# Scores ahead of the attentions in odd steps of a pipelined graph attention

**Trace summary.** One profiled execution on the slowest core, in us unless ns is written; L12 is line 12 of the kernel. 1 busy time (PEld: TensorE's weight loads), 2 busy tenths in 40 slices (PEclk: granted clock), 3 DMA queues, 4 the chain that ended last, 5 costly groups with the idle time before them and its releaser, 6 DMA issues.

```text
span 1112.8 us, 37846 instructions
## 1 busy us (share of the span) xinstructions
PE 1089.6 (98%) x12324; PEld 1023.4 (92%) x12324; DVE 1055.8 (95%) x4235; ACT 886.4 (80%) x3858; POOL 826.5 (74%) x1159
## 2 busy tenths in 40 slices
PE   6799999999999999999999999999999999999997
PEld 5789999999999999999999999999999999999996
DVE  5899999999999999999999999999999999999986
ACT  4888888887887887888788788788888878878875
POOL 5677777877877877877877777777778778778753
DMA  6377787787787777777877877877877877877763
GB/s 189 108 233 236 231 266 233 233 269 224 242 263 221 253 252 228 257 248 226 261 240 231 264 230 234 264 232 232 269 226 237 264 228 244 261 229 241 238 200 132
DMA packets 147379, 260.56 MB, mean 234 GB/s; under 512 B 16240, under 2 KB 131184, under 8 KB 147184
## 3 DMA queue, kind: packets, MB, share of 16 engines
q1 hardware_dynamic: 129328, 160.62, 45.0%
q10 hardware_dynamic: 17856, 97.53, 28.5%
HBM read 134.61 MB, written 123.47 MB: 232 GB/s over the span
## 4 chain that ended last, share of the span: by engine, by line
PE 93%; ACT 3%; DVE 2%; issue 1%; POOL 1%; DMA 0%; ACTq 0%; POOLq 0%
PE ps_turn L440 70%; PE ps_scores L491 10%; PE ps_turn L501 8%; PE ps_turn L453 5%; ACT probs L703 2%; DVE scores L861 1%; ACT qk_t L676 0%; POOL h_rows L329 0%; PE ps_scores L532 0%; DMA x_in<-in_x 0%; PE ps_turn L609 0%; PE ps_scores L453 0%; PE ps_scores L440 0%; POOL rstd L322 0%; DVE probs L923 0%
## 5 line engine op out<-in xcount | busy, mean ns | idle before, releaser
L703 ACT ACTIVATE probs<-scores,minus_max 128x128 f32<-128x128 f32 x1536 | 597.8, 394 | 108.0 <-DVE minus_max L861 108.0
L345 POOL TENSOR_TENSOR probs<-probs,factor 128x512 f32<-128x512 f32 x381 | 385.9, 1041 | 263.0 <-DVE factor L894 263.0
L861 DVE CUSTOM_DVE_ANT_0 scores<-ps_scores,adj_in 128x128 f32<-128x128 f32 x1536 | 334.5, 286 | 3.5 <-PE ps_scores L491 2.9
L703 ACT ACTIVATION_READ_ACCUMULATOR probs<-scores,minus_max 128x1 f32 x1536 | 295.1, 192 | 0.0
L879 DVE STREAM_TRANSPOSE turned<-probs 128x1536 f32<-128x1536 f32 x125 | 221.8, 1774 | 0.4 <-POOL probs L345 0.4
L870 DVE TENSOR_REDUCE max_abs<-scores 128x12 f32<-128x1536 f32 x128 | 221.7, 1732 | 0.0
L440 PE MATMUL ps_turn<-h_hi,w_k_hi 128*128 128x256 f32 x576 | 167.5, 291 | 4.8 <-DVE h_lo L848 3.2
L440 PE MATMUL ps_turn<-h_hi,w_q_hi 128*128 128x256 f32 x576 | 167.2, 290 | 4.7 <-DVE h_lo L848 4.7
L440 PE MATMUL ps_turn<-h_hi,w_q_lo 128*128 128x256 f32 x576 | 162.5, 282 | 0.0
L440 PE MATMUL ps_turn<-h_lo,w_q_hi 128*128 128x256 f32 x576 | 162.3, 282 | 0.0
L440 PE MATMUL ps_turn<-h_lo,w_k_hi 128*128 128x256 f32 x576 | 161.8, 281 | 0.0
(11 more groups left out here) (84 smaller groups left out, 2370.0 us busy)
## 6 DMA issues: line engine op xcount, KB each, us to landing
aside<-turned SPq DMA_DIRECT2D x500, 192.0 KB, 4.9
attn_t<-aside ACTq DMA_DIRECT2D x124, 768.0 KB, 5.8
x_in<-in_x SPq DMA_DIRECT2D x128, 192.0 KB, 6.5
out_rows_dram<-out_rows SPq DMA_DIRECT2D x128, 192.0 KB, 4.3
adj_in<-in_adj SPq DMA_DIRECT2D x128, 64.0 KB, 5.2
attn_t<-aside SPq DMA_DIRECT2D x1, 768.0 KB, 5.4
w_q<-in_L_gnn_Wq SPq DMA_DIRECT2D x1, 576.0 KB, 5.3
w_k<-in_L_gnn_Wk SPq DMA_DIRECT2D x1, 576.0 KB, 6.5
```

The lines of the kernel that those rows point to most:

```text
L345: nc.gpsimd.tensor_tensor(probs[:, b, of, :], probs[:, b, of, :], factor[:, b, of].unsqueeze(2).to_broadcast([128, quads, nodes]), ALU.mul ...
L703: last = nc.scalar.activation(probs[:, b, h, :], scores[:, b, h // quads, h % quads, :], ACT.Exp, scale=-1.0, bias=minus_max[:, b, h // qu ...
L861: last = nc.vector.tensor_tensor_reduce(out=scores[:, graph % 2, t, j, :], in0=ps_scores[j][:, t * nodes:(t + 1) * nodes], in1=adj_in[:, p ...
```

**Starting point.**

| | before |
|---|---|
| median of 3 runs | 1115.23 us (1115.21 to 1115.79) |
| the profiled execution's own time | 1114.65 us |
| its span | 1112.8 us |
| TensorE busy | 1089.6 us, 98% |
| weight loads of TensorE | 1023.4 us, 92% |
| VectorE busy | 1055.8 us, 95% |
| ScalarE busy | 886.4 us, 80% |
| GpSimd busy | 826.5 us, 74% |
| granted clock of TensorE, mean | 1.0 |

**Computes.**

```python
h = jnp.maximum(_layernorm(x, axis=-1), 0.0)
q = (h @ Wq.T).reshape(B, N, 12, 32)
k = (h @ Wk.T).reshape(B, N, 12, 32)
v = (h @ Wv.T + bv).reshape(B, N, 12, 32)
a = jnp.einsum('bnhd,bmhd->bhnm', q, k) * 384 ** -0.5 + adj[:, None, :, :]
a = jnp.where(jnp.all(a == 0, axis=-1)[..., None], -jnp.inf, a)
a = jnp.nan_to_num(jax.nn.softmax(a, axis=-1))
o = jnp.einsum('bhnm,bmhd->bnhd', a, v).reshape(B, N, 384)
return x + o @ Wo.T + bo
```

**Modification.** In odd steps TensorE computes the scores of graph s ahead of the two attentions, instead of behind them. On VectorE the sums of the first two banks of scores with the adjacency go ahead of the rests of the attentions, and those of the other two banks stay behind them; in even steps, which have no attentions, the order is as it was. ScalarE's order is unchanged.

```diff
             def step(s):
                 pair_ahead = there(first_of(s) + PAIR)
+                if there(s):
+                    make_scores(s)
                 if s % 2 and there(s - 5):
                     attend(s, "av0")
                     attend(s, "av1")
-                if there(s):
-                    make_scores(s)
                 if there(s + 4):
                     transpose_h(s)
                 if pair_ahead:
...
                 if there(s + 7):
                     mean(s + 7)
+                if there(s):
+                    bias_scores(s, 0)
+                    bias_scores(s, 1)
                 if s % 2 and there(s - 5):
                     rest_of_o(s - 5)
                     rest_of_o(s - 4)
                 if there(s):
-                    for j in range(quads):
-                        bias_scores(s, j)
+                    bias_scores(s, 2)
+                    bias_scores(s, 3)
                 if there(s + 4):
                     rest_of_h(s)
```

**Outcome.** Run time went up by 0.6%.

The changed kernel took 1122.12 us (1121.84 to 1122.18, 4 runs), against 1115.51 us of the kernel before on the same chip: a ratio of 1.006, 95% interval 1.0048 to 1.0071, so 5.4 to 7.9 us slower. The span grew by 7.4 us, from 1112.8 to 1120.2 us.

What follows compares the result with a forecast made beforehand. The prediction took TensorE to bound the kernel, with no work removed; a late copy of v costing about 0.1 us in each of 61 odd steps adds 6 us, giving 1121 us, range 1112 to 1129 us.

Steps and rivals of the forecast that it cites:

- main cause: ScalarE's copy of v, behind the first attention's rounding, ends too late for qk0 in odd steps: 6 us in 61 steps.
- TensorE bounds: TensorE, busy 98% of the span, alone carries the steady chain of waits: attentions 1.45 us, scores 0.88 us.
- a cheaper switch: On TensorE, one switch 0.1 us shorter, copy in time: 61 steps give back 6 us, 1109 us; faster by over 0.2%: 0.18.
- The slack of 0.8 us: Between the end of ScalarE's copy of v and qk0's weights; the copy moves 0.88 us later, so 0.08 us are missing.
- The loss of a step: On TensorE at qk0 in each odd step: 0.08 us missing, about 0.1 us with the hand-over.
- the hand-over: From ScalarE's copy of v to qk0: loss about 0.1 us a step with it; if slow, near 0.2 us, 1127 us.
- VectorE's part called off the path: On VectorE, sums of two banks (1.3 us) ahead of the rests and earlier first exponentials: both off the path.
- The first rest: On VectorE, should end near 504.2 us, still ahead of the output projection's weights at 504.52 us.

**Why the prediction was right in its main cause, and where it was thin.**

**The main cause.** The kernel became 6.6 us slower because ScalarE's copy of v, queued behind the rounding of the first attention, now ends too late for the product qk0 (the first of q and k of the next pair), which needs v's PSUM bank. In odd steps qk0's weights load 0.41 us behind the transposes' instead of 0.28, right behind the end of that copy. With the copy alone moved ahead of that rounding, the changed kernel took 1114.31 us, level with the kernel before (ratio 0.9993, 0.9984 to 1.0003), and the distance was 0.28 us again. With the copy put still later, behind both roundings, it took 1161.05 us; the same late copy in the kernel before was free (1114.2 us against 1115.37 us).

**TensorE bounds, so a new order pays only where its switches from one kind of work to the next get shorter: held.** Scores and attentions take 0.88 and 1.45 us in either order, and with the copy moved ahead of the rounding a pair of steps takes 16.84 us, as before. The way by which the forecast could have ended on the other side, a cheaper switch, was not there, and neither was a dearer one.

**The slack of 0.8 us between the copy's end and qk0's weights, used up by scores of 0.88 us: held.** Counted from the first weight load of the step's scores or attentions, whichever come first, the copy was to end at 2.68 us and ended at 2.69 us. ScalarE sat idle for 1.40 us ahead of the rounding, with v finished (the record of its last matmul ends at 504.98 us, the rounding starts at 506.72 us), and did not take the copy in the meantime. The Trainium skill says why, in "PSUM — Partial Sum Buffer", section "Engine vs sequencer instructions": the queues of ScalarE, VectorE and GpSimd are strictly first in, first out. The trace agrees: in every odd step between 100 and 1000 us the copy starts 0.38 or 0.39 us behind the rounding's start.

**The loss of a step: a little small.** The forecast was 0.1 us a step, 0.08 us by the copy's end and 0.02 us for the hand-over; the runs showed a distance longer by 0.14 us: the copy ended 0.09 us past the place where qk0's weights had loaded before (2.69 against 2.60 us into the step), and the hand-over took 0.05 us. The chain lost 0.12 us of it, times 61 odd steps 7.3 us, against a span longer by 7.4 us and a median longer by 6.6 us. Forecast were 6 us and 1121 us; measured 1122.12 us.

**VectorE's part called off the path: true of the change, but not of VectorE.** The first rest ended in time, 3.10 us into the step (forecast 3.35), and the exponentials' wait for VectorE between 100 and 1000 us fell from 86.4 to 32.8 us; with the copy moved ahead it was 32.8 us too, and the kernel no faster than before. But the forecast put VectorE's part aside as "off the path" and gave the order there no price. With TensorE's part of the change alone the kernel took 1150.1 us: the rests, which now come late, stood ahead of all the sums, and VectorE's idle time reached TensorE through the low part of h, for which the weights of qk2 (the third of q and k in the step) waited (12.8 us in 56 waits between 100 and 1000 us). VectorE's part earned nothing over the kernel before; it avoided 28 us that TensorE's part would have cost.

**How to see it.** The busy shares did not move (98% and 92% in both). The sign was one distance, from the transposes' weight load to qk0's, repeated in every odd step: 0.41 us where even steps and the kernel before have 0.28. The Trainium skill, "Perfetto Trace Analysis", section "Optimization Strategy", says that consistent bubbles on the engine that should be saturated can mean too little SBUF or PSUM for the next tile. The trace agrees in that the product waits for a bank of PSUM: with the copy put behind both roundings it names the releaser (0.75 us of idle weight loading, ended by ScalarE's copy). But no bank had to be added here: with the same four banks in the ring, the earlier copy was enough.

**What to carry to other kernels.**

When products are swapped on a saturated engine, list for each ring buffer behind them who must empty it and what stands ahead of that reader in its own in-order queue: a wait for a swapped product, put ahead of an unrelated copy, carries the delay to the copy's buffer. Compare the slack of that copy (here 0.8 us) with the length of what was moved ahead (0.88 us). A copy that needs nothing new should not stand behind an operation that waits; moved ahead of it here, it gave all the loss back, though no more than that. Look for the same on the other engines: here VectorE's sums had to move along with the scores, or 28 us more would have been lost.

**What the runs showed of the hardware.**

The hand-over from ScalarE's copy to the weight load that waited for it took about 0.05 us (507.60 to 507.65 us), and the same when the wait was much longer (507.61 to 507.66 us with the copy last). TensorE's weight loading paused equally long at changes of weight shape in either order: 0.25 us of idle weight loading behind the 128x128 weights of v, whether 32x128 or 128x32 ones follow, and 0.20 us behind the 128x32 ones of the attentions, whether 32x128 or 128x128 ones follow.
